# A fused conditional residual block on eight cores: the helper calls of all five engines laid out in another order

## The chip, the cores and the metric

One Trainium2 chip, all 8 of its cores, each with its own share of the batch and no exchange between them. The time is device microseconds of the slowest core. An execution starts all cores together, so one slow core sets the result.

## The reference, cut to what matters

The input is 32 sequences of 128 positions and 512 channels. Four blocks follow each other, each added to the residual.

```
x = x + (x @ W0[subject].T + b0[subject])
h = relu(x @ W1[lang] + b1[lang]);  y = x + h @ W2[lang] + b2[lang]
x = x + layernorm(y) * gamma[lang] + beta[lang]
ctx = causal_ema(x, tau_ctx)
g   = x * sigmoid([x, ctx] @ Wg.T + bg)
m   = 0.5 + sigmoid(gelu(x @ Wn1.T + bn1) @ wn2.T + bn2)      # 32 factors per position
temporal = sum over d of causal_ema(g * m[d], tau[d]) * softmax(blend)[d]
s   = gelu(x @ Wsoma.T + bsoma) * sigmoid(temporal @ Wtemp.T + btemp)
x = x + layernorm(s @ Wout.T) * gamma2 + beta2
x = x + zX * lap_x(x) + zY * lap_y(x) + zR * x * (1 - x)
```

The first two blocks pick their weights by an index of each sequence. The third runs 32 recurrences over time.

## The kernel before, in words

Each core has four sequences, numbered b = 0 to 3, each a tile of 128 positions (the partitions) by 512 channels. Two sequences make a pair p; the third block works on pairs, the others on single sequences.

*Front.* For a sequence, `l0(b, half)` multiplies the transposed input with a gathered table of weights in two halves. `x_plus_b0(b)` on POOL (GpSimd) adds the bias, `x1_row(b)` on DVE (VectorE) adds both, `x1_turn(b)` turns the tile on PE (TensorE), `hidden(b)` and `adapter(b)` are the two products of the adapter with `relu(b)` between them, and `y_row`, `y_stats`, `y_aggregate`, `centred`, `x2_row` on DVE with `rstd1(b)` on POOL are the layer norm. `spread_ln(b, part)` copies rows of gamma and beta to all partitions by a product on PE and `copy_ln` on ACT (ScalarE).

*Third block, per pair.* `gate_ctx`, `gate_x`, `soma_part`, `gate_part` and `project` are products against weights that are split into a high and a low part, three products for one, so that float32 precision is kept: `hi_part(matrix, a)` on ACT makes the high part of a quarter of a matrix, `lo_part(matrix, a)` on DVE (for `TEMP` on POOL) the low one. `ctx_sums` is the recurrence of the context on DVE. The 32 recurrences are done in chunks: `chunk_weights(p, n)` on PE makes weights, `chunk_terms(p, n)` on DVE multiplies, `add_terms(p, n)` on POOL adds (L459), ten numbers n in a row; `state`, `blend_state`, `spread_states`, `tn_copy`, `tn_turn` and `temporal` carry the state from chunk to chunk.

*End, per sequence.* `out_stats`, `out_aggregate`, `out_centred`, `x3_row` on DVE with `rstd2` on POOL are the last layer norm; `neighbours` (POOL), `square` (ACT), `lap` (PE), `lap_sum` and `final` (DVE) are the Laplacian; `store` on SP (SyncE) writes the result.

*What sets the order.* Nothing is scheduled by a tool. Every engine runs one straight list of helper calls, written by hand at the end of its block, and takes them strictly in that order. Each helper waits on semaphores for its inputs and for the buffers that it overwrites; while it waits, everything behind it on that engine waits as well. This holds for the transfers also: SP issues the loads of inputs and of the five matrices (`load_x`, `load_xT`, `load_matrix`, `load_wn1`, `load_gamma_beta`), POOL the gathers by index (`gather_w0`, `gather_w1`, `gather_ln`), and an issue stands in the list like any other call. Waits that matter below:

- `load_xT(b)` for b of 2 and 3 waits for both halves of `l0(b - 2)`; `load_matrix(SOMA)` for all low parts of WG_CTX; `load_matrix(TEMP)` for `l0(2)`, the bias sum of sequence 2 and the gather of W1 for sequence 3; `load_matrix(OUT)` for `l0(3)` and `x_plus_b0(3)`.
- `gather_w0(b, half)` for b of 2 and 3 waits for the same half of `l0(b - 2)`, since it overwrites its weights.
- `hi_part(matrix, 0)` waits for the matrix to land.
- `x2_hi(2)` waits for both `soma_part(0, .)`, `chunk_terms(p, n)` from n = 4 on for sums of `add_terms` two numbers back.

## Time and profile before

| what | us |
| --- | --- |
| median of 3 runs | 168.5 (167.98 to 175.58) |
| profiled execution, span of its slowest core | 165.9 |
| median less span | 2.6 |
| spans of the eight cores | 161.3 to 165.9 |
| PE, DVE, POOL, ACT busy in the slowest core | 136.2, 119.7, 93.8, 64.3 |

The span runs from the first to the last instruction of a core. The difference of 2.6 us to the timed median is what lies around the instructions, and is taken as unchanged. A line number in a row is the line of the kernel's file; where a helper is called many times, all its calls have one line.

### The profile page before, as it was taken

The numbers are of one execution on the slowest core, as the hardware profiler recorded it, in microseconds if no ns is written. First come the engines' busy times: TensorE is split into PE (matmuls) and PEld (weight loads), VectorE is DVE, ScalarE is ACT, GpSimd is POOL, SyncE is SP. The second block draws the span as 40 slices with busy tenths as digits, with TensorE's granted clock in tenths as the row PEclk, the third lists the DMA queues.
The fourth block names the chain that finished last, engine by engine and source line by source line (L and its number), as shares of the span: only waits on it lengthen the run. The fifth ranks groups of instructions, "written<-read, shape, count | busy, mean of one in ns | idle before, by whom it ended". The sixth has DMA issues, their size and how long they took to land.

```text
span 165.9 us, 2303 instructions; the slowest of 8 cores (161.3 to 165.9 us)
## 1 busy us (share of the span) xinstructions
PE 136.2 (82%) x796; PEld 104.3 (63%) x796; DVE 119.7 (72%) x211; ACT 64.3 (39%) x129; POOL 93.8 (57%) x117
## 2 busy tenths in 40 slices
PE   0934699769999968799699999999998998998470
PEld 0832346146459757789599878689886566966210
DVE  0007919996699999976953679196875898996783
ACT  4009465546451781350844431352240512361020
POOL 6375057946774505398999975085884300670390
PEclk9995589975899999999999999999999999999965
DMA  0899988997339789050000000000000000002003
GB/s 4 261 227 349 324 264 267 288 330 302 139 26 267 280 237 380 19 190 0 4 0 0 0 4 0 0 0 4 2 0 0 0 0 0 4 0 91 35 0 126
DMA packets 7438, 18.35 MB, mean 111 GB/s; under 512 B 866, under 2 KB 1378, under 8 KB 7428
## 3 DMA queue, kind: packets, MB, share of 16 engines
q1 hardware_dynamic: 5188, 9.18, 17.5%
q0 software_dynamic: 2048, 8.93, 17.0%
q10 hardware_dynamic: 192, 0.11, 0.3%
q8 instruction: 6, 0.10, 0.2%
q14 instruction: 4, 0.03, 0.1%
HBM read 17.17 MB, written 1.05 MB: 110 GB/s over the span
## 4 chain that ended last, share of the span: by engine, by line
PE 35%; DVE 26%; POOL 18%; issue 11%; DMA 6%; ACT 2%; DVEq 0%; POOLq 0%
PE bank L1283 8%; PE bank L1297 6%; PE bank L1430 6%; POOL work L459 6%; DMA w_land<-in_w_rows,rows_t 6%; PE bank L1466 4%; PE bank L1276 3%; DVE vj L947 3%; PE bank L1444 3%; DVE wg_r L861 2%; POOL wtemp_r L431 2%; DVE work L1039 2%; POOL w_land L326 2%; DVE work L1078 2%; POOL ln_land L400 2%
## 5 line engine op out<-in xcount | busy, mean ns | idle before, releaser
L1283 PE MATMUL bank<-x2h,wg_r 128*128 128x256 f32 x192 | 24.6, 284 | 3.4 <-DVE bank L994 1.9
L1283 PEld LDWEIGHTS bank<-x2h,wg_r 128*128 128x128 f32 x192 | 23.4, 188 | 4.8 <-DVE bank L994 2.0
L459 POOL TENSOR_TENSOR work<-work 128x448 f32<-128x448 f32 (+6 forms) x28 | 22.8, 814 | 3.6 <-DVE work L1039 1.5
L1297 PE MATMUL bank<-w_land,work 128*128 128x512 f32 x32 | 18.4, 723 | 2.3 <-DMA w_land<-in_w_rows,rows_t 2.3
L1039 DVE TENSOR_TENSOR work<-bank,work 128x512 f32<-128x512 f32 (+7 forms) x32 | 13.2, 450 | 7.7 <-POOL work L459 4.8
L411 POOL TENSOR_TENSOR work<-work,scal 128x1 f32<-128x1 f32 x8 | 2.5, 311 | 28.5 <-DVE work L1082 17.8
L1430 PE MATMUL bank<-gh,amath 128*128 128x512 f32 x48 | 13.3, 409 | 1.0 <-DVE work L1039 1.0
L326 POOL DMA_INDIRECT w_land<-in_w_rows,rows_t x8 | 8.2, 1030 | 9.3 <-PE bank L1297 7.1
L1050 DVE TENSOR_TENSOR w_land<-bank,blend_n 128x512 f32<-128x512 f32 x16 | 10.9, 689 | 3.4 <-PE bank L1430 3.4
L1297 PEld LDWEIGHTS bank<-w_land,work 128*128 128x128 f32 x32 | 7.0, 234 | 10.0 <-issue 10.0
L1466 PE MATMUL bank<-wout_r,x2h 128*128 128x512 f32 x48 | 12.2, 400 | 0.8 <-DVE work L1104 0.8
L1283 PE MATMUL bank<-th,wtemp_r 128*128 128x256 f32 x96 | 12.4, 285 | 0.0
L1283 PE MATMUL bank<-x2h,wsoma_r 128*128 128x256 f32 x96 | 12.1, 282 | 0.0
L1283 PEld LDWEIGHTS bank<-th,wtemp_r 128*128 128x128 f32 x96 | 11.6, 188 | 0.6 <-issue 0.5
L1283 PEld LDWEIGHTS bank<-x2h,wsoma_r 128*128 128x128 f32 x96 | 11.5, 188 | 0.0
L446 POOL TENSOR_TENSOR amath<-work,amath 128x512 fp32r<-128x512 f32 x4 | 5.2, 1292 | 11.0 <-ACT amath L659 11.0
L1276 PE MATMUL bank<-ident,work 128*128 128x128 f32 x48 | 7.5, 281 | 4.7 <-DVE work L953 2.2
L1430 PEld LDWEIGHTS bank<-gh,amath 128*128 128x128 f32 x48 | 8.3, 188 | 4.8 <-issue 1.3
L982 DVE TENSOR_TENSOR wtemp_r<-work,wtemp_r 2x512 fp32r<-2x512 f32 x3 | 2.0, 674 | 12.7 <-ACT wtemp_r L564 12.7
L1276 PEld LDWEIGHTS bank<-ident,work 128*128 128x128 f32 x48 | 5.4, 140 | 9.1 <-DVE work L953 4.4
L1466 PEld LDWEIGHTS bank<-wout_r,x2h 128*128 128x128 f32 x48 | 8.8, 188 | 3.1 <-issue 1.2
L1401 PE MATMUL bank<-ms,vj 128*128 128x256 f32 (+7 forms) x64 | 10.0, 279 | 0.7 <-DVE work L1039 0.7
(172 smaller groups left out, 295.6 us busy)
## 6 DMA issues: line engine op xcount, KB each, us to landing
work<-in_L_cond_Wg SPq DMA_DIRECT2D x2, 1024.0 KB, 12.8
work<-in_x SPq DMA_DIRECT2D x4, 256.0 KB, 8.0
work<-in_xT SPq DMA_DIRECT2D x4, 256.0 KB, 8.0
work<-in_L_cond_Wsoma SPq DMA_DIRECT2D x1, 1024.0 KB, 8.7
w_land<-in_L_cond_Wtemp SPq DMA_DIRECT2D x1, 1024.0 KB, 7.2
w_land<-in_L_cond_Wout SPq DMA_DIRECT2D x1, 1024.0 KB, 9.9
gamma_beta_t<-in_gamma_beta SPq DMA_DIRECT2D x1, 512.0 KB, 8.1
out<-work SPq DMA_DIRECT2D x2, 256.0 KB, 2.1
```

What stands on the lines that cost most here:

```text
L326: g_.indirect_dma_start(dst, None, table, bass.IndirectOffsetOnAxis(ap=rows_t[:, 0, b:b + 1], axis=0)).then_inc(S[f"w0_loaded_{b % 2}_{hal ...
L446: g_.tensor_tensor(amath[:, 1], amat, amath[:, 0].bitcast(f32), ALU.subtract).then_inc(S["amatlo_ready"], 1)
L459: g_.tensor_tensor(dst, dst, src, ALU.add).then_inc(S["acc_ready"], 1)
L947: v_.scalar_tensor_tensor(vj[lows, j], blend_n[lows, :], alpha_j[lows, j:j + 1], vj[lows, j].bitcast(f32), ALU.mult, ALU.subtract).then_in ...
L1039: ins = v_.tensor_tensor(dst, src, g_q[p][:, 2 * half:2 * half + 2, :, 0:width], ALU.mult)
L1050: v_.tensor_tensor(u[:, s_], RING[k % 2][:, :], blend_n[:, :], ALU.mult).then_inc(S["u_ready"], 1)
L1276: ins = nc.tensor.transpose(dst[:, a * P:(a + 1) * P], src[:, a * P:(a + 1) * P], ident[:, :])
L1283: ins = mm(dst, weight[:, w_part, first_block + a, o * P:(o + 1) * P], act[:, x_part, a], start=(not onto and a + w_part + x_part == 0), s ...
L1297: ins = mm(ROWS[b % 2][:, :], xT[:, b % 2, a], w0_land[:, b % 2, a * C:(a + 1) * C], start=(a == 0), stop=(a == CC - 1))
L1401: ins = mm(RING[n % 2][:, at_:at_ + 2 * width], vj[:, j, a * P:(a + 1) * P], ms[:, :, 0:width], start=True, stop=True)
L1430: ins = mm(RING[k % 2][:, :], amath[:, a_part, s_ * P:(s_ + 1) * P], gh[:, g_part], start=(a_part + g_part == 0), stop=(a_part == 1))
L1466: ins = mm(OUTS[r][:, :], sgh[:, x_part, a, r * T:(r + 1) * T], wout_r[:, w_part, a], start=(a + x_part + w_part == 0), stop=(a == CC - 1 ...
```

## The change

Each engine keeps its helper calls, and so its operations, buffers, transfers and waits; only their order in the list changes, in some 200 places. Cut to the places that are spoken of below, with `...` where lines are left out:

```diff
@@ SP @@
             load_row_ids()
             load_ids()
+            load_matrix(WG_CTX)
+            load_wn1()
+            load_xT(0)
             load_x(0)
             load_x(1)
-            load_xT(0)
-            load_matrix(WG_CTX)
             load_xT(1)
             load_xT(2)
-            load_wn1()
-            load_x(3)
+            load_xT(3)
             load_x(2)
-            load_xT(3)
             load_matrix(WG_X)
             load_matrix(SOMA)
+            load_x(3)
+            load_gamma_beta()
             load_matrix(TEMP)
-            load_gamma_beta()
             load_matrix(OUT)
+            store(0)
             store(1)
-            store(0)
...
@@ POOL @@
+            make_ln_pick()
             make_row_numbers()
-            make_ln_pick()
+            make_iotas()
             gather_ln_rows()
-            make_identity()
             table_rows()
-            make_iotas()
             gather_w0(0, 0)
             gather_w0(0, 1)
+            make_identity()
+            make_rows_mat()
             gather_w0(1, 0)
+            gather_w0(1, 1)
             gather_w1(0)
-            gather_w0(1, 1)
             gather_w1(1)
+            x_plus_b0(0)
             gather_w0(2, 0)
-            x_plus_b0(0)
...
-            make_rows_mat()
             state_weights(3)
+            x2_plus_beta(0)
             add_terms(1, 2)
...
             add_terms(1, 7)
+            x2_plus_beta(1)
             add_terms(1, 8)
...
             rstd2(2)
+            neighbours(2)
             rstd2(3)
-            neighbours(2)
             neighbours(3)
@@ ACT @@
+            load_consts()
+            logs()
+            hi_part(WG_CTX, 0)
             pick_ln()
-            load_consts()
+            mod_weights()
             ln_hi(0)
             ln_hi(1)
...
             mod_rows(0)
+            wg_tanh(0, 0)
+            hi_part(OUT, 0)
             x1_turned(3)
+            wg_tanh(0, 1)
             relu(3)
...
+            amat_hi(2)
             t_hi(0)
+            wg_tanh(1, 1)
             tn_copy(1)
-            wg_tanh(1, 1)
-            amat_hi(2)
             t_hi(1)
...
@@ DVE @@
-            lap_factors()
...
             temporal(0)
+            lap_factors()
...
+            lap_sum(0)
             soma_gate_lo(1, 0)
-            lap_sum(0)
-            final(0)
             lap_sum(1)
...
@@ PE @@
             warm_up(0)
+            warm_up(2)
+            blend_turn()
+            spread_ln(0, 0)
             warm_up(1)
-            blend_turn()
-            warm_up(2)
-            spread_ln(0, 0)
             spread_ln(0, 1)
             l0(0, 0)
+            blend_rows()
             l0(0, 1)
...
             state(3, 3)
+            project(0, 0)
+            spread_states(3)
             project(1, 0)
-            spread_states(3)
             tn_turn(3)
```

POOL in the front, after the gathers of sequences 0 and 1 (before). L326 is `gather_w0`, L333 `gather_w1`, L395 `x_plus_b0`, L400 `x1_plus_b2`, L405 `x1_plus_beta`.

```order
L333 DMA w_land<-in_w_rows,rows_t 128x1025
L326 DMA w_land<-in_w_rows,rows_t 128x1024
L395 TENSOR_TENSOR work<-work,w_land 128x512
L326 DMA w_land<-in_w_rows,rows_t 128x1536
L400 TENSOR_TENSOR ln_land<-ln_land,work 128x512
L326 DMA w_land<-in_w_rows,rows_t 128x1024
```

The same place now:

```order
L333 DMA w_land<-in_w_rows,rows_t 128x1025 x2
L395 TENSOR_TENSOR work<-work,w_land 128x512
L326 DMA w_land<-in_w_rows,rows_t 128x1024
L326 DMA w_land<-in_w_rows,rows_t 128x1536
L326 DMA w_land<-in_w_rows,rows_t 128x1024
L400 TENSOR_TENSOR ln_land<-ln_land,work 128x512
L395 TENSOR_TENSOR work<-work,w_land 128x512
```

The first bias sum has moved ahead of the gather that waits for `l0(0, 0)`, and three gathers now stand together behind it.

DVE from the copy of the blend rows (L937) to the first layer norm, before. L861 is `lo_part`, L947 `vj_lo_part`, L953 `x1_row`, L959 `y_row`, L866 `low_rows`.

```order
L937 COPY blend_n<-bank 128x512
L866 MEMSET lo_rows 32x1 x4
L861 SCALAR_TENSOR_TENSOR wg_r<-work,wg_r 128x512 x2
L947 SCALAR_TENSOR_TENSOR vj<-blend_n,prep,vj 64x512
L953 TENSOR_TENSOR work<-bank,work 128x512
L947 SCALAR_TENSOR_TENSOR vj<-blend_n,prep,vj 64x512
L861 SCALAR_TENSOR_TENSOR wg_r<-work,wg_r 128x512
L959 TENSOR_TENSOR work<-bank,ln_land 128x512
```

And now (L982 is `ln_lo(2)`, L942 `mod_weights`):

```order
L937 COPY blend_n<-bank 128x512
L982 TENSOR_TENSOR wtemp_r<-work,wtemp_r 2x512
L947 SCALAR_TENSOR_TENSOR vj<-blend_n,prep,vj 64x512
L953 TENSOR_TENSOR work<-bank,work 128x512
L942 TENSOR_TENSOR wn_r<-prep,wn_r 128x512
L947 SCALAR_TENSOR_TENSOR vj<-blend_n,prep,vj 64x512
L953 TENSOR_TENSOR work<-bank,work 128x512
L959 TENSOR_TENSOR work<-bank,ln_land 128x512
```

Both `x1_row(0)` and `x1_row(1)` now stand behind the blend copy, and three low parts of WG_CTX that stood ahead of the first `y_row` are gone from there.

PE from the first `gate_ctx` (L1283 with wg_r) to the first `soma_part` (wsoma_r), before. L1297 is `l0`, L1312 `hidden`, L1317 `adapter`, L1336 `mod`, L1276 a turn, L1341 `mod_turn`, L1401 `chunk_weights`. In the numbered banks 4 and 5 are the two halves of the gate.

```order
L1283 MATMUL bank5<-x2h,wg_r 128x256 x24
L1276 MATMUL bank1<-ident,work 128x128 x4
L1341 MATMUL bank2<-ident,work 128x128 x2
L1283 MATMUL bank4<-x2h,wg_r 128x256 x24
L1312 MATMUL bank1<-work,w1_land 128x128 x4
L1283 MATMUL bank5<-x2h,wg_r 128x256 x24
L1401 MATMUL bank6<-ms,vj 128x256 x2
L1317 MATMUL bank3<-w1_land,work 128x512
L1401 MATMUL bank7<-ms,vj 128x256 x2
L1283 MATMUL bank4<-x2h,wsoma_r 128x256 x24
```

And now:

```order
L1283 MATMUL bank4<-x2h,wg_r 128x256 x24
L1276 MATMUL bank1<-ident,work 128x128 x4
L1341 MATMUL bank2<-ident,work 128x128 x2
L1283 MATMUL bank5<-x2h,wg_r 128x256 x24
L1401 MATMUL bank6<-ms,vj 128x256 x2
L1283 MATMUL bank4<-x2h,wsoma_r 128x256 x24
L1312 MATMUL bank1<-work,w1_land 128x128 x4
L1401 MATMUL bank7<-ms,vj 128x256 x2
```

The products `hidden(3)` and `adapter(3)` have moved from between the parts of the gate to behind the first `soma_part`, and with them the second `chunk_weights`.

## Rows read from the trace of the kernel before

**Rows 1.** Cores view: span and mean granted clock of the slowest core.

```profile
core 7: 165.9 us, clock 0.926
```

**Rows 2.** Windows view: stretch, then busy time of the engines, clock, DMA share, GB/s.

```profile
25.00:71.00 46.00, 39.65 (x210) 28.03 (x210) 41.63 (x61) 23.09 (x48) 26.02 (x25) 0.93 0.72 230
83.00:110.00 27.00, 26.77 (x196) 22.97 (x196) 16.38 (x26) 10.57 (x23) 18.32 (x21) 1.00 0.00 1
```

**Rows 3.** Timeline of POOL and DVE in the front: start, us, line, releaser.

```profile
22.55 0.95 POOL L326 DMA_INDIRECT w_land<-in_w_rows,rows_t  x1 [7.10 <-PE bank L1297]
23.53 1.27 POOL L395 TENSOR_TENSOR work<-work,w_land 128x512 f32<-128x512 f32 x1
...
24.90 0.69 DVE L953 TENSOR_TENSOR work<-bank,work 128x512 f32<-128x512 f32 x1 [3.44 <-POOL work L395]
...
33.88 0.69 DVE L953 TENSOR_TENSOR work<-bank,work 128x512 f32<-128x512 f32 x1
...
36.97 0.68 DVE L959 TENSOR_TENSOR work<-bank,ln_land 128x512 f32<-128x512 f32 x1
...
43.37 0.69 DVE L959 TENSOR_TENSOR work<-bank,work 128x512 f32<-128x512 f32 x1 [1.50 <-PE bank L1317]
```

**Rows 4.** The start: a stretch of the windows view, then PE, ACT and POOL timelines.

```profile
16.00:20.00 4.00, 2.11 (x3) 1.11 (x4) 3.71 (x11) 1.89 (x4) 0.00 (x0) 0.50 1.04 327
...
9.71 1.16 PE L1495 MATMUL bank<-ident 128*128 128x128 f32 x8
...
17.89 7.44 PE L1297 MATMUL bank<-w_land,work 128*128 128x512 f32 x12 [2.28 <-DMA w_land<-in_w_rows,rows_t]
...
12.08 1.67 ACT L564 ACTIVATE wtemp_r<-work 2x512 fp32r<-2x512 f32 x3 [9.57 <-DMA work<-in_ln_rows,row_ids]
...
32.06 1.23 POOL L326 DMA_INDIRECT w_land<-in_w_rows,rows_t  x1 [0.16 <-issue]
```

**Rows 5.** DMA issues: transfer, queue, count, KB, us from issue to landing.

```profile
work<-in_L_cond_Wg SPq DMA_DIRECT2D x1, 1024.0 KB, 12.7
...
work<-in_L_cond_Wsoma SPq DMA_DIRECT2D x1, 1024.0 KB, 8.7
...
w_land<-in_L_cond_Wout SPq DMA_DIRECT2D x1, 1024.0 KB, 9.9
```

**Rows 6.** Timeline of PE from the first gate_ctx to the second soma_part.

```profile
49.63 3.11 PE L1283 MATMUL bank<-x2h,wg_r 128*128 128x256 f32 x24
...
64.50 1.05 PE L1312 MATMUL bank<-work,w_land 128*128 128x128 f32 x8
...
67.41 3.10 PE L1283 MATMUL bank<-x2h,wg_r 128*128 128x256 f32 x24 [1.86 <-DVE bank L994]
...
75.70 3.05 PE L1283 MATMUL bank<-x2h,wsoma_r 128*128 128x256 f32 x24
```

**Rows 7.** Timeline around the start of the second pair's sums, POOL and DVE.

```profile
108.32 1.29 POOL L446 TENSOR_TENSOR amath<-work,amath 128x512 fp32r<-128x512 f32 x1 [6.66 <-ACT amath L659]
108.35 1.82 DVE L1009 SCALAR_TENSOR_TENSOR work<-work 128x512 f32<-128x512 f32 x1
...
109.91 0.84 POOL L380 TENSOR_SCALAR_AFFINE_SELECT rows_mat<-rows_mat 128x128 f32<-128x128 f32 x2
...
113.48 1.17 POOL L459 TENSOR_TENSOR work<-work 128x448 f32<-128x448 f32 x1 [1.49 <-DVE work L1039]
```

**Rows 8.** Timeline of the end: PE and DVE.

```profile
134.40 1.57 PE L1466 MATMUL bank<-wout_r,x2h 128*128 128x512 f32 x6
...
148.24 1.02 DVE L1110 SCALAR_TENSOR_TENSOR w_land<-w_land,zt 128x512 f32<-128x512 f32 x1
...
158.12 1.03 POOL L468 TENSOR_TENSOR w_land<-w_land 128x510 f32<-128x510 f32 x1
...
158.24 1.46 DVE L1099 SCALAR_TENSOR_TENSOR w_land<-w_land,work 128x512 f32<-128x512 f32 x1
...
159.76 2.08 PE L1475 MATMUL bank<-w_land,lap_mat 128*128 128x512 f32 x2 [1.10 <-DVE w_land L1099]
```

289 lines of the change are left out of this document (140 added, 149 removed).

## Prediction

> **What bounds the kernel now.** I read the spans of the cores first, then the table by stretches, then the timelines of the stages in which an engine stands idle with work left, since an order can only win or lose there. The slowest core takes 165.9 us [rows 1]; the median of the runs is 168.5, so 2.6 us lie around the span, and I carry every term over one to one.
>
> Three stages have different limits. In the front, from 25 to 71 us, DVE is busy 41.6 of 46 us and PE 39.7 [rows 2]: both are nearly full, and DVE is the one whose results are waited for. From 83 to 110 PE is busy 26.8 of 27 us [rows 2]: an order can give nothing inside, it only passes on how early the stretch begins. After 110 a chain through POOL's sums, DVE and PE carries the end.
>
> The reader is to see one fault in the front. POOL sits 7.10 us on a gather that waits for `l0(0, 0)`, and only then does the first bias sum, 1.27 us, start at 23.53 [rows 3]. The gather that brings its data was issued before the one that started `l0(0, 0)` had landed, so the wait is mostly one of place: I let the data be there by 20. DVE's first `x1_row` waits 3.44 us for it. Then DVE comes to the second `x1_row` at 33.88, being in a run of low parts, and to the second `y_row` at 43.37 [rows 3].
>
> **The change, part by part.** Nothing is added or removed, so each term is a wait that goes or comes.
>
> *1. The start: 0 us, from -2 to +2.* What can start `l0(0, 0)` is its gather, which ended PE's wait at 17.89 [rows 4]. POOL now makes the row numbers' gather about 1 us sooner, since `make_iotas` is done while the indices are still under way, so the gather should land near 16.7 (an estimate, as are all times of the new order here). Ahead of `l0(0, 0)` on PE stand two `spread_ln` and a `warm_up`, and these now hang on a longer chain: ACT must first split a quarter of WG_CTX and the weights Wn1, whose transfers it now waits for. The old issue of WG_CTX took 12.7 us with three others ahead [rows 5]; in first place and 1.4 us sooner I let it land at 11.6, and Wn1 behind it at 13.5. Then come 0.9 us for Wn1, two `ln_hi` of 0.56 each (three took 1.67, [rows 4]), a low part of 0.67 on DVE, `spread_ln` 0.5 to 1.0, `warm_up` 1.16 [rows 4], `spread_ln` again: 18.0 to 19.2. That is 0.1 to 1.3 us later than now. Against this stands the clock. At 16 to 20 us the granted clock is 0.50, the 1.2 GHz level, after PE had done little from 10.9 on [rows 4]; twelve instructions of `l0` took 7.44 us there. The warm-ups now run from about 10.4, closer to `l0`. If PE is then at 2.4 GHz, the first four of the twelve, which I estimate at 3.8 us of the 7.44, give back up to half of that. I take the two as cancelling; the ends are the gate alone and the clock alone.
>
> The Trainium skill, "SBUF — State Buffer", section "SBUF: two separate sides", says that POOL cannot write the descriptors of a gather while DVE runs a wide float32 operation within SBUF. By it the six first gathers, which now fall together with DVE's exponents, would each be late by up to one such operation. The rows bear on it only loosely: a gather's issue took 0.95 us with DVE idle and 1.23 us with DVE busy [rows 3, 4]. At 0.28 us each the six would cost 1.7 us, which is inside the upper end of this term.
>
> *2. The front up to `gate_x(0, 1)`: -4 us there, -1.6 us after the next stretch.* The first bias sum moves ahead of the waiting gather: its end goes from 24.8 to about 21, so `x1_row(0)` now waits for `l0` alone, 1.2 us sooner. DVE then has fewer calls before the second `x1_row` (three low parts behind it), which comes when its bias sum is made, near 29 and not at 33.88. `adapter(0)`, `y_row(0)`, `adapter(1)`, `y_row(1)` follow at 30.5, 31.7, 34 and 35, by 0.69 us for each operation on DVE and 1.0 for an adapter, against 36.97 and 43.37 now [rows 3]. Two things take some of this back: `x2_row(0)` now stands behind `y_row(1)`, and `rstd1(0)` on POOL behind two gathers, so the first layer norm ends near 38, still before the second `y_row` of now. PE reaches the first `gate_ctx` near 46.7, against 49.63 [rows 6], and from there DVE's removed calls (`lap_factors` alone 2.6 us with its stalls) bring the second `gate_x` from 67.41 [rows 6] to 63.5. What hides the moved `lap_factors` is DVE's idle time from 83 to 110, 27 less 16.4 us [rows 2]; without it, it costs six small operations, 1.1 us.
>
> Then PE takes it back. Between `gate_x(0, 1)` and the second `soma_part` there is now more to do: `hidden(3)`, 1.05 us [rows 6], and `adapter(3)`, 1.0, were done in PE's idle time before 67.41 or just behind it, and the second `chunk_weights` stands behind `soma_part(0, 0)` and `hidden(3)`, so DVE's terms wait. By count, three products of 3.0, hidden, adapter, a turn and five chunk weights, the second `soma_part` begins near 74.1 and not at 75.70 [rows 6]: -1.6 us. The bounds: -4 if PE has slack there that I don't see, 0 if DVE's calls fall together with POOL's and stretch. The full stretch from 83 to 110 then passes the 1.6 us on.
>
> *3. The second pair: -1.7 us, from -3 to 0.* At 108.35 one DVE operation of 0.69 takes 1.82 us while POOL works at 1.29 beside it, and POOL's matrix for the Laplacian follows [rows 7]. In the new order `amat_hi(2)` stands ahead of `t_hi(0)`, so POOL's part is done some 6 us earlier, the matrix is made in the start (1.2 us of POOL there), and `wg_tanh(1, 1)` ahead of `tn_copy(1)` lets `gated(1, 1)` run in DVE's idle time. `add_terms(1, 2)`, now at 113.48 [rows 7], comes 3.3 us earlier instead of 1.6: -1.7. `x2_plus_beta(1)`, 1.3 us, now stands inside the row of sums, but behind the last one that DVE waits for; `x2_plus_beta(0)` is covered by POOL's wait of 1.49 us for DVE [rows 7], and costs up to its 1.3 us without it.
>
> The Trainium skill, same page, section "Who interferes with whom", calls this an exclusive lock between POOL and DVE when both read SBUF, taken by whichever starts first. By that rule this term is a matter of a few hundred ns in the start of two calls, and could be nothing. The 1.82 us row agrees with the rule.
>
> *4. The end: +0.8 us, from -1 to +2.5.* `project(1, 0)`, half of 1.57 us and more with its weights, say 1.4, now runs between `spread_states(3)` and `tn_turn(3)`; the copy on ACT hides 0.65 of it: +0.75. `final(0)`, 1.02 us [rows 8], no longer stands before `lap_sum(1)`, for which PE's last projections wait: -0.95. In the tail `neighbours(2)`, 1.03 and 0.64 us, stands before `rstd2(3)`, and the last statistics stand behind `x3_row(2)`: the last `x3_row` starts near 159.9 instead of 158.24, but without its stall of 0.7 (1.46 us against 0.75, [rows 8]), so `lap(3)`, 2.08 us [rows 8], starts 1.0 later: +1.0. SP's stores change places at no cost, since only the last one ends the run.
>
> The sum: 0 - 1.6 - 1.7 + 0.8 = -2.5 us, so 163.4 for the span and 166.0 for the time.
>
> **The rivals.**
>
> *A. The front's gain is kept.* PE absorbs the moved products, as PE has 6.3 us idle between 25 and 71 [rows 2], and the clock is up at the start: -1, -4, -1.7, +0.8 make -5.9, so 162.6. Against it: from `gate_x(0, 1)` on my count leaves PE no idle time.
>
> *B. The order does nothing.* The gate at the start costs its 1.3 us and the lock in the second pair its 1.7: the sum is +0.5, minus some of the front; 168.2. For it: DVE's total work is the same, and it was busy nine tenths of the front.
>
> *C. ACT stands on the transfer of OUT, slower.* `hi_part(OUT, 0)` is now right behind `wg_tanh(0, 0)`, ahead of `x1_turned(3)`, `wg_tanh(0, 1)` and `relu(3)`. OUT's issue waits for `x_plus_b0(3)`, hence for `load_x(3)`, which is now queued on SP behind SOMA, which waits for the last low part of WG_CTX. SOMA took 8.7 us and OUT 9.9 [rows 5]. If SOMA is issued at 50, x of sequence 3 is there at 60, OUT is issued at 62 and lands at 72; then `wg_tanh(0, 1)` is at 73 against 70.5 now (67.41 and 3.10, [rows 6]), the terms and the second `soma_part` come 2.5 us later than now, and with term 4 and a cold start (+0.8, +1.3) minus part of term 3 that is +3.5 us: 172. It decides from a landing of OUT later than 65, the end of `gate_x(0, 1)`; I expect 62 to 65, so it is close.
>
> **How the numbers follow.** A measurement of this kernel can tell about 2% from no change, 3.4 us: faster is below 165.1, slower above 171.9. The forecast, 164.0 to 168.0, gets 0.48; A, 160.5 to 164.0, 0.21; B 0.18; C 0.13, of which four fifths are over 171 or near it. Of the forecast's share 0.17 lies below 165.1, with A 0.38; slower by over 2% 0.11; the rest, 0.51, is within 2%. The time is that of the forecast. The range from 160.5 to 171.5 takes in A, B and the nearer part of C.
>
> **What would show it.** Right: POOL's first bias sum without a gather's wait before it; the second `y_row` before 38; the first `gate_ctx` near 47; the second `gate_x` near 63.5 and yet the second `soma_part` not before 73; the operation of L1009 at 0.7 in both calls of the second pair; `add_terms(1, 2)` near 110; the last `lap` a microsecond later after the last projection than now. Wrong: `l0(0, 0)` held by `spread_ln` past 19.5, which would shift everything; ACT idle before `hi_part(OUT, 0)` by more than 2 us; a granted clock of 0.5 beyond 30 us for more than 5 us; or a `soma_part` that keeps the whole gain.

## The result: 0.8% slower, and the profile after

The changed kernel takes 168.92 us in the median against 167.95 for the kernel before on the same chip (20 runs each), a ratio of 1.0084, 95% interval 1.0045 to 1.0123. (Ratios and mean spans here leave out runs in which a die was slowed as a whole.) The mean span over the eight cores is 164.5 us, against 163.2 for the kernel before in the next set of runs. Forecast were 166.0 us and a gain. The loss is small, under the 2% that the forecast took as its measure of a change, but its interval leaves out 1.

The cores view of the profile after, beside [rows 1]:

```profile
core 2: 167.1 us, clock 0.950
core 3: 163.8 us, clock 0.945
...
core 7: 161.6 us, clock 0.976
```

The windows view of core 2, columns as in [rows 2]:

```profile
16.00:20.00 4.00, 4.00 (x10) 2.23 (x10) 2.37 (x8) 3.96 (x9) 0.52 (x1) 1.00 0.99 358
25.00:71.00 46.00, 40.18 (x217) 28.13 (x216) 35.05 (x47) 21.98 (x44) 27.38 (x27) 0.96 0.78 241
83.00:110.00 27.00, 25.95 (x168) 22.51 (x168) 18.83 (x33) 8.91 (x20) 15.69 (x16) 0.89 0.00 1
```

DVE is relieved in the front (35.1 us busy, not 41.6), as meant, but from 83 to 110 the granted clock of this core is 0.89 where it was 1.00; on six of the other cores it is 1.00, on core 3 0.98. Over the whole span the clock went the other way: its median over the cores is 0.96, and was 0.93. Between 30 and 42 us every core of the kernel before stands at the lower level for 3 to 10 us (granted clock 0.57 to 0.86), and after it is 0.94 to 1.00. Core 7 before, then core 2 after:

```profile
30.00:42.00 12.00, 9.36 (x25) 5.04 (x25) 10.24 (x15) 6.97 (x13) 7.92 (x8) 0.74 0.88 303
...
30.00:42.00 12.00, 8.94 (x38) 5.12 (x37) 6.54 (x10) 4.50 (x9) 9.35 (x10) 0.96 0.97 321
```

To see where the time goes I read the start of one operation in each stage on all eight cores and took medians (e1 to e18 are the experiments below):

| start of, us | before | after | e1 | e6 | e10 | e13 | e18 |
|---|---|---|---|---|---|---|---|
| `l0(0, 0)` | 16.1 | 18.4 | 17.1 | 16.7 | 18.2 | 14.6 | 15.5 |
| `x1_row(1)` | 32.0 | 30.9 | 29.5 | 28.4 | 29.2 | 30.5 | 27.5 |
| `x2_row(0)` | 38.7 | 39.0 | 37.6 | 36.0 | 36.7 | 37.2 | 35.5 |
| `ctx_sums(0, 1)` | 63.1 | 62.3 | 61.0 | 61.8 | 60.4 | 62.1 | 59.6 |
| `chunk_terms(0, 1)` | 70.0 | 73.0 | 71.3 | 72.8 | 70.9 | 69.5 | 70.2 |
| `ctx_sums(1, 0)` | 84.1 | 86.1 | 84.3 | 86.1 | 84.4 | 83.6 | 83.6 |
| `ctx_sums(1, 1)` | 95.7 | 98.8 | 97.0 | 98.9 | 97.1 | 95.2 | 94.9 |
| `add_terms(1, 2)` | 111.2 | 112.2 | 110.4 | 112.3 | 110.5 | 108.9 | 109.2 |
| `blend_state(2, 0)` | 123.2 | 123.8 | 122.1 | 123.9 | 122.2 | 120.6 | 120.9 |
| `final(3)` | 160.2 | 161.2 | 159.2 | 161.1 | 159.5 | 159.0 | 158.9 |

From one row to the next, after less before: +2.2 at the start; -0.3 from `l0(0, 0)` to `ctx_sums(1, 0)`; -1.4 from there to `blend_state(2, 0)`; +0.3 to `final(3)`. The sum is +0.9, near the 0.97 us between the two medians of the runs.

Each column is one execution, and tenths between columns are not to be trusted. Four more profiles have the same start as the kernel before (e2, e12, e13, e17) and `l0(0, 0)` at 14.6 to 15.1; three more have that of the changed kernel (e3, e4, e7), at 18.4 to 19.4; six more that of e1, at 16.6 to 18.2. So the changed start is late by 2.2 us at the least.

The start on core 2, PE's timeline, then ACT's, against [rows 4]:

```profile
13.99 1.19 PE L1487 MATMUL bank<-wtemp_r 2*128 2x512 f32 x2 [1.36 <-DVE wtemp_r L982]
15.11 2.08 PE L1495 MATMUL bank<-ident 128*128 128x128 f32 x8
17.12 1.22 PE L1487 MATMUL bank<-wtemp_r 2*128 2x512 f32 x2
18.26 3.78 PE L1297 MATMUL bank<-w_land,work 128*128 128x512 f32 x4
...
11.79 0.63 ACT L729 ACTIVATE wn_r<-prep 128x512 fp32r<-128x512 f32 x1 [1.08 <-DMA prep<-in_L_cond_Wn]
12.52 1.13 ACT L564 ACTIVATE wtemp_r<-work 2x512 fp32r<-2x512 f32 x2
```

`l0(0, 0)` (L1297) waits for nothing before it on PE. ACT waits for Wn1, then come `ln_hi`, a low part, `spread_ln`, `warm_up(1)`, `spread_ln`: the chain of term 1. And PE was busy from 13.99 on, yet four products take 3.78 us (3.5 to 3.8 on all eight cores), where in e8 below they take 1.9 to 2.2: the pace of the lower level, 1.2 GHz. The clock of 1.00 in core 2's row for 16 to 20 us says nothing against it: this core's trace holds no record of the clock before 24 us, and the view counts a missing record as 1.00. Core 0's begins at 11.6 us:

```profile
16.00:20.00 4.00, 4.00 (x12) 2.61 (x12) 2.20 (x9) 3.95 (x8) 0.58 (x1) 0.50 0.99 351
```

The front on core 2, POOL's and DVE's timelines, against [rows 3]:

```profile
19.48 1.81 POOL L395 TENSOR_TENSOR work<-work,w_land 128x512 f32<-128x512 f32 x1 [4.82 <-DMA w_land<-in_w_rows,rows_t]
22.95 0.97 POOL L326 DMA_INDIRECT w_land<-in_w_rows,rows_t  x1 [1.66 <-PE bank L1297]
26.19 1.22 POOL L326 DMA_INDIRECT w_land<-in_w_rows,rows_t  x1 [2.27 <-issue]
...
29.98 1.26 POOL L395 TENSOR_TENSOR work<-work,w_land 128x512 f32<-128x512 f32 x1
...
31.35 0.69 DVE L953 TENSOR_TENSOR work<-bank,work 128x512 f32<-128x512 f32 x1 [3.97 <-POOL work L395]
...
38.12 0.69 DVE L959 TENSOR_TENSOR work<-bank,work 128x512 f32<-128x512 f32 x1 [2.37 <-issue]
...
39.51 1.63 DVE L978 SCALAR_TENSOR_TENSOR work<-work,ln_land 128x512 f32<-128x512 f32 x1
```

The first bias sum no longer stands behind a gather, but the second is at 29.98, behind three gathers and a sum, and DVE waits 3.97 us for it. Then `x2_row(0)` (L978) stands behind `y_row(1)`. PE, behind it, against [rows 6]:

```profile
41.20 1.11 PE L1276 MATMUL bank<-ident,work 128*128 128x128 f32 x4 [2.38 <-DVE work L978]
42.10 3.11 PE L1297 MATMUL bank<-w_land,work 128*128 128x512 f32 x4
...
50.63 3.08 PE L1283 MATMUL bank<-x2h,wg_r 128*128 128x256 f32 x24
...
64.22 3.07 PE L1283 MATMUL bank<-x2h,wg_r 128*128 128x256 f32 x24
...
71.99 1.05 PE L1312 MATMUL bank<-work,w_land 128*128 128x128 f32 x8
...
75.65 3.05 PE L1283 MATMUL bank<-x2h,wsoma_r 128*128 128x256 f32 x24
```

The first `gate_ctx` is at 50.63, where it was 49.63; the second `gate_x` at 64.22 instead of 67.41; the second `soma_part` at 75.65, where it was 75.70. But these are single cores, and that of [rows 6] is the latest of the eight before. In the medians the first `gate_ctx` goes from 47.6 to 48.9, the second `gate_x` from 64.4 to 63.6, and the second `soma_part` from 72.6 to 75.2. Note the four products of 3.11 us behind a wait of 2.38.

DVE and POOL on core 2 around the second pair, against [rows 7]:

```profile
64.07 3.41 DVE L861 SCALAR_TENSOR_TENSOR wsoma_r<-work,wsoma_r 128x512 fp32r<-128x512 f32 x1
...
99.27 2.50 DVE L861 SCALAR_TENSOR_TENSOR wout_r<-w_land,wout_r 128x512 fp32r<-128x512 f32 x2
101.69 1.22 DVE L994 TENSOR_TENSOR_SCAN bank<-ctx_decay,bank 128x512 f32<-128x512 f32 x1
...
105.76 0.68 DVE L1009 SCALAR_TENSOR_TENSOR work<-work 128x512 f32<-128x512 f32 x1
...
109.51 1.76 DVE L1009 SCALAR_TENSOR_TENSOR work<-work 128x512 f32<-128x512 f32 x1
...
108.99 1.73 POOL L425 TENSOR_TENSOR work<-work,gamma_beta_t 128x512 f32<-128x512 f32 x1
...
115.08 1.15 POOL L459 TENSOR_TENSOR work<-work 128x448 f32<-128x448 f32 x1 [4.36 <-DVE work L1039]
```

`gated(1, 1)` has begun at 106.6 in the median (106.0 before) although `ctx_sums(1, 1)` is 3.1 us later than before: the pair is shorter. But the operation itself is not. The two rows of L1009 are `gated(1, 0)`, 0.68 us, and `gated(1, 1)`, 1.76 us, and on all eight cores it is so; before they took 0.68 and 1.82. POOL's low part is gone from beside the second one, and `x2_plus_beta(0)` (L425) stands there in its place. And two low parts of OUT, 2.50 us, now run straight into that `ctx_sums(1, 1)`. The first row is `lo_part(SOMA, 2)`: 0.68 us on every core before, it took 1.4 to 3.4 us on all eight cores, beside POOL's low part of TEMP and state weights.

The end on core 2, DVE, POOL and PE, against [rows 8]:

```profile
157.95 0.69 DVE L1078 BATCH_NORM_STATS2 work<-bank 128x6 f32<-128x512 f32 x1
...
160.21 0.75 DVE L1099 SCALAR_TENSOR_TENSOR w_land<-w_land,work 128x512 f32<-128x512 f32 x1
...
158.11 1.04 POOL L468 TENSOR_TENSOR w_land<-w_land 128x510 f32<-128x510 f32 x1 [0.92 <-DVE w_land L1099]
...
161.01 2.07 PE L1475 MATMUL bank<-w_land,lap_mat 128*128 128x512 f32 x2 [1.80 <-DVE w_land L1099]
```

### The profile page after: what moved, and what is told of

The parts are those of the page before. It is cut to its first block, busy times and chain, and to the rows that moved or that the text cites. A ratio compares the mean times of both kernels' runs of the same rounds, so it can differ in the third digit from the quotient of the medians.

```text
span 167.1 us, 2304 instructions; the slowest of 8 cores (161.6 to 167.1 us)
## 1 busy us (share of the span) xinstructions
PE 139.3 (83%) x796; PEld 107.4 (64%) x796; DVE 117.0 (70%) x211; ACT 64.9 (39%) x129; POOL 92.9 (56%) x117
## 3 DMA queue, kind: packets, MB, share of 16 engines
HBM read 17.17 MB, written 1.05 MB: 109 GB/s over the span
## 4 chain that ended last, share of the span: by engine, by line
PE 51%; DVE 26%; issue 6%; DMA 6%; POOL 4%; ACT 4%; SPq 1%; DVEq 0%; POOLq 0%; ACTq 0%
PE bank L1283 19%; PE bank L1466 6%; DMA prep<-in_L_cond_Wn 6%; PE bank L1297 5%; PE bank L1430 4%; PE bank L1276 3%; DVE vj L947 3%; PE bank L1401 3%; DVE wsoma_r L861 3%; DVE w_land L1050 2%; DVE work L978 2%; PE bank L1444 2%; PE bank L1475 2%; DVE wg_r L861 2%; DVE bank L994 2%
## 5 line engine op out<-in xcount | busy, mean ns | idle before, releaser
L1283 PE MATMUL bank<-x2h,wg_r 128*128 128x256 f32 x192 | 27.2, 302 | 0.5 <-DVE x2h L988 0.5
L1283 PEld LDWEIGHTS bank<-x2h,wg_r 128*128 128x128 f32 x192 | 25.6, 206 | 2.3 <-DVE x2h L988 1.5
L459 POOL TENSOR_TENSOR work<-work 128x448 f32<-128x448 f32 (+6 forms) x28 | 21.6, 770 | 8.5 <-DVE work L1039 6.6
L1297 PE MATMUL bank<-w_land,work 128*128 128x512 f32 x32 | 18.7, 720 | 0.0
L411 POOL TENSOR_TENSOR work<-work,scal 128x1 f32<-128x1 f32 x8 | 2.0, 250 | 20.4 <-DVE work L1082 17.7
L1283 PE MATMUL bank<-th,wtemp_r 128*128 128x256 f32 x96 | 13.0, 289 | 0.0
L1283 PE MATMUL bank<-x2h,wsoma_r 128*128 128x256 f32 x96 | 12.2, 283 | 0.7 <-DVE wsoma_r L861 0.7
L1495 PE MATMUL bank<-ident 128*128 128x128 f32 x24 | 5.9, 434 | 8.3 <-POOL ident L356 8.3
L1283 PEld LDWEIGHTS bank<-th,wtemp_r 128*128 128x128 f32 x96 | 11.8, 188 | 1.0 <-issue 1.0
L395 POOL TENSOR_TENSOR work<-work,w_land 128x512 f32<-128x512 f32 x4 | 6.2, 1540 | 10.7 <-DMA work<-in_x 5.9
L1283 PEld LDWEIGHTS bank<-x2h,wsoma_r 128*128 128x128 f32 x96 | 11.5, 188 | 0.9 <-DVE wsoma_r L861 0.9
L1276 PE MATMUL bank<-ident,work 128*128 128x128 f32 x48 | 8.1, 293 | 4.6 <-DVE work L978 3.6
L1297 PEld LDWEIGHTS bank<-w_land,work 128*128 128x128 f32 x32 | 7.0, 238 | 7.0 <-issue 7.0
L326 POOL DMA_INDIRECT w_land<-in_w_rows,rows_t x8 | 8.2, 1027 | 5.9 <-issue 3.6
L1495 PEld LDWEIGHTS bank<-ident 128*128 128x128 f32 x24 | 5.3, 329 | 8.9 <-POOL ident L356 8.3
L1276 PEld LDWEIGHTS bank<-ident,work 128*128 128x128 f32 x48 | 5.7, 147 | 8.1 <-DVE work L978 4.6
## 6 DMA issues: line engine op xcount, KB each, us to landing
work<-in_x SPq DMA_DIRECT2D x4, 256.0 KB, 10.3
```

The costliest lines, as they stand in the source:

```text
L326: g_.indirect_dma_start(dst, None, table, bass.IndirectOffsetOnAxis(ap=rows_t[:, 0, b:b + 1], axis=0)).then_inc(S[f"w0_loaded_{b % 2}_{hal ...
L395: g_.tensor_tensor(xs[:, b], xs[:, b], w0_land[:, b % 2, CC * C:(CC + 1) * C], ALU.add).then_inc(S["xb0_ready"], 1)
L459: g_.tensor_tensor(dst, dst, src, ALU.add).then_inc(S["acc_ready"], 1)
L1276: ins = nc.tensor.transpose(dst[:, a * P:(a + 1) * P], src[:, a * P:(a + 1) * P], ident[:, :])
L1283: ins = mm(dst, weight[:, w_part, first_block + a, o * P:(o + 1) * P], act[:, x_part, a], start=(not onto and a + w_part + x_part == 0), s ...
L1297: ins = mm(ROWS[b % 2][:, :], xT[:, b % 2, a], w0_land[:, b % 2, a * C:(a + 1) * C], start=(a == 0), stop=(a == CC - 1))
```

## The experiments

**First, one suspected fault each.** e1_start takes `l0(0, 0)` out of the chain behind Wn1:

```diff
 ACT         pick_ln()
-            mod_weights()
             ln_hi(0)
             ln_hi(1)
+            mod_weights()
 PE          warm_up(2)
+            warm_up(1)
             blend_turn()
             spread_ln(0, 0)
-            warm_up(1)
             spread_ln(0, 1)
```

> The changed kernel with the start's chain shortened: the third warm-up stands ahead of both spreads of the layer norm's rows on PE, and Wn1 is split on ACT behind the two first ln_hi. Theory S (the start is what the change lost): in the changed kernel the first l0 begins at 18.3 us in the median core, 2.2 us later than before, held by the transfer of Wn1 (0.9 us of ACT behind it) and by 2.0 us of warm-up between the two spreads; with both out of the way it begins when its gather lands, near 16.9, x1_row(0) comes 1.2 to 2 us sooner, and the end with it, so the kernel is 0.5 to 1.2 us faster than the changed one and about level with the kernel before. Theory M (the front is bounded further on, by PE and DVE from 40 us on, and what the start wins is lost there): x1_row(0) comes as much sooner, but the first chunk_terms stays within 0.5 us of the changed kernel's 69.7, and so does the end.

Measured: 167.89 us in the median, ratio to before 1.0086 (1.0046 to 1.0126); mean span 163.9 against 164.5 in the changed kernel. `l0(0, 0)` begins at 17.1, now at the landing of its gather; about half of the excess was this chain (1.3 of 2.2 us at `l0`). The rest of the start is the gather itself. The ratio shows nothing of the gain (it was 1.0084), so what the chain costs at the end is not shown by this run alone.

e2_bias_first, on the kernel before: `x_plus_b0(0)` ahead of `gather_w0(2, 0)`, term 2's fault of place alone.

> The kernel before with a single move: x_plus_b0(0) ahead of the gather that waits for l0(0, 0). Theory of the prediction: the wait of one of place cost 1.2 us at x1_row(0), and the front passes it on; x1_row(0) goes from 23.0 to 21.8 in the median core, and the end comes 0.5 to 1.2 us sooner. Rival: DVE and the second sequence bound the front, x1_row(1) stays at 32.0 within 0.3 us, and the time does not change within 0.3 us.

No ratio came of it: two runs are left, 166.4 and 164.5 us, with a mean span of 161.8, below every other kernel here, which two runs are too few to rest on. In its profile the bias sum starts when its data lands, at 16.9 to 19.4 us, so the wait was one of place, as the prediction had it. Counted on each core from its own `l0(0, 0)`, `x1_row(0)` begins after 5.4 to 6.7 us, where it was 6.7 to 7.0; in the median this is 0.8 us sooner, and `x1_row(1)` is 0.8 sooner too. Of `ctx_sums(1, 0)` nothing can be said: it scatters from 64.7 to 69.0 us behind `l0(0, 0)`. Inconclusive for the time; the fault of place is worth 0.8 us at `x1_row(0)`, not 1.2.

e3_weights_first, on the changed kernel: `chunk_weights(0, 1)` ahead of `soma_part(0, 0)`.

> The changed kernel with chunk_weights(0, 1), 0.4 us, ahead of soma_part(0, 0) on PE. Theory P (DVE's and POOL's terms are late because these weights stand behind 4 us of products): chunk_terms(0, 1) moves from 73.0 to about 70.5 in the median core, add_terms(0, 2) stays bounded by chunk_terms(0, 2) and gains at most 0.5, and the time gains 0 to 0.5 us, since POOL's sums of the first pair end level with before already. Rival (the chunk terms carry the stretch from 70 to 83): the end gains 1 us or more.

1.0121 (1.0041 to 1.02), mean span 164.6: no gain, though `chunk_terms(0, 1)` came 1.2 us sooner behind `l0(0, 0)`. The place of these weights isn't the middle's limit.

e4_tail, on the changed kernel: `neighbours(2)` behind `rstd2(3)`, DVE's last twelve calls as before.

> The changed kernel with the tail's order of before on DVE and POOL: both statistics first, rstd2(3) ahead of neighbours(2). Theory T: the changed tail costs 1.5 us between the statistics of sequence 2 and the last x3_row (5.0 us against 3.7 in the median core), so x3_row(3) comes 1.3 us sooner and the time is 0.8 to 1.4 us shorter, level with the kernel before. Rival: the last Laplacian product waits for something else (PE's clock, the bank), x3_row(3) comes sooner and the end gains less than 0.4 us.

1.0061 (1.0013 to 1.011), mean span 164.2. From the last pair's first statistics to `final(3)`, core by core: 8.1 us, 8.5 after and 8.1 before. The end costs 0.4 and this gives it back.

**Then whole stages.** e5_loads_as_before is e1 with SP's loads in the old order, and with ACT's and DVE's first split of WG_CTX and rows of mod where they were:

```diff
 SP          load_ids()
-            load_matrix(WG_CTX)
-            load_wn1()
-            load_xT(0)
             load_x(0)
             load_x(1)
+            load_xT(0)
+            load_matrix(WG_CTX)
```

> e1_start with the start's loads and the first steps on their results placed as in the kernel before: the loads of WG_CTX and Wn1 go behind those of x and x^T again, ScalarE forms hi_part(WG_CTX, 0) behind copy_ln(0, 1) and the rows of mod behind x2_hi(0), VectorE lo_part(WG_CTX, 0) and its rows of mod where they stood before. In e1_start l0(0, 0) began at 17.1 us in the median core, at the landing of gather (0, 0), which was issued at 5 us and took 11.8; in the kernel before the gather issued at 8.35 took 9.4 and l0 began at 16.1. Theory (the two big loads put first, 655 KB of them, delay the gather through the shared 16 DMA engines): the gather lands at 15 to 16, l0(0, 0) begins 1.0 to 2.0 us earlier than in e1_start (15.1 to 16.1), and the end comes as much earlier, mean span over the cores 162.0 to 163.0 against 163.9 in e1_start, ratio to before 0.993 to 1.0. Rival (the gather's landing is set by its own descriptors and not by what is queued beside it): l0 begins at 17 as in e1_start and the time stays at 163.9, ratio 1.008. Second rival: l0 is early, but gather (0, 1), at 19.4, or the half-rate TensorE takes it back; then x1_row(0) starts at 24 as in e1_start.

`l0(0, 0)` begins at 15.8, 1.3 us sooner: the theory's first half. But the kernel is slower, 1.0197 (1.013 to 1.0264). `x2_row(0)` is 0.4 us sooner than in e1, `x2_lo(1)` behind it 2.4 later. The windows view shows what came with it: seven of eight cores run PE at the lower level for 3 to 10 us between 38 and 56 (the length of the stretch times twice what the granted clock lacks of 1.00).

e6_front is e1 with the two late places of the front mended:

```diff
 POOL        gather_w0(2, 0)
+            x_plus_b0(1)
...
+            rstd1(0)
             x1_plus_beta(1)
-            rstd1(0)
 DVE         x2_row(0)
+            y_row(1)
```

> e1_start with the front's two late places mended: GpSimd's x_plus_b0(1) behind gather_w0(2, 0) again and rstd1(0) ahead of x1_plus_beta(1), VectorE's y_row(1) behind x2_row(0). In e1_start x1_row(1) began at 29.5 us, y_row(0) at 31.8 and x2_row(0) at 37.6 in the median core, although y_row(1) came 3.6 us earlier than before. Theory (the front lost its gain because y_row(1) and the gathers' descriptors stand ahead of the chain to x2_row(0)): x2_row(0) begins at 35.5 to 36.2, and the row chain passes 1.0 to 1.5 us of it on to chunk_turn(1, 0) and the end, mean span 162.5 to 163.0, ratio to before 0.996 to 1.0. Rival (the front is bound by landing gathers and by TensorE at half rate, so that an earlier row waits later): x2_row(0) earlier by over 1 us, but ctx_sums(0, 0) and chunk_turn(1, 0) within 0.5 us of e1_start, span 163.9, ratio 1.008.

Again the row chain did as expected (`x2_row(0)` 1.7 us sooner) and nothing came of it: 1.0222 (1.0137 to 1.0307). Five cores were at the lower level for 3 to 7 us; they took 17.4 us from `x2_row(0)` to `ctx_sums(0, 0)`, the other three 15.7 (medians).

e7_pair_undone puts the second pair of the changed kernel back: ACT's `wg_tanh(1, 1)` and `amat_hi(2)` behind `tn_copy(1)`, DVE's `gated(1, 1)` behind `temporal(1)`, POOL's matrix ahead of `state_weights(3)`.

> The changed kernel with its second pair's order on ScalarE, VectorE and GpSimd as before: wg_tanh(1, 1) and amat_hi(2) behind tn_copy(1), gated(1, 1) behind temporal(1), make_rows_mat ahead of state_weights(3). The profile after had ctx_sums(1, 1) to add_terms(1, 2) in 13.4 us against 15.4 before, though the end kept little of it. Theory (the pair's gain is real and reaches the end): this stretch takes 15.0 to 15.6 again, and the kernel is 1.0 to 2.0 us slower than the changed one, ratio to before 1.013 to 1.020. Rival (the gain only makes up what the later chunk_turn(1, 1) cost, so the GpSimd sums behind it set the time): the stretch longer by 2 us but the end within 0.5 us of the changed kernel, ratio 1.005 to 1.011.

1.0307 (1.0203 to 1.0411) from two runs, mean span 167.1, so 2.6 more than the changed kernel. From `ctx_sums(1, 1)` to `add_terms(1, 2)` it took 14.8 us against 13.4 after and 15.4 before. The pair's new order pays, by this stretch 1.4 us; in the profile `l0(0, 0)` was also 1.0 us later than after, which the edit does not touch.

e8_two_more_warm_ups is e1 with `warm_up(3)` and `warm_up(0)` ahead of `l0(0, 0)`.

> e1_start with two more warm-up groups, warm_up(3) and warm_up(0), right ahead of l0(0, 0) on TensorE; they add matmuls whose result nobody reads. In e1_start TensorE waits 0.4 to 2.3 us for gather (0, 0) and l0's first four matmuls then take 3.7 us, in which full rate would be 1.9. Theory (TensorE is slow there because it came in from a wait): l0(0, 0)'s four take 1.9 to 2.4 us, x1_row(0) starts 0.5 to 1.5 us earlier than in e1_start at 24.1, and the span is up to 1.0 us shorter, 163.0 to 163.9. Rival (the rate comes back only later, whatever stands in front, and the added groups only push l0 back): l0(0, 0) begins 0.5 to 2.0 us later, its four still take 3.7, and the span is longer by as much, 164.4 to 165.9.

Both were half right: the four products took 1.9 to 2.2 us on every core, 3.3 and more on six of e1's; but they began 1.3 later, so their end came only 0.3 sooner. 1.0149 (1.0061 to 1.0236).

**Then PE's level.** The theory by now: each gain makes PE wait in a new place, it falls to the lower level behind the wait, and the gain is gone. e10_front_kept_warm is e6 with unread products in those waits:

```diff
+            def keep_warm(groups):
+                pe.wait_ge(S["blend_copied"], 1)
+                for part in range(groups):
+                    warm_up(part)
...
+            keep_warm(1)
             x2_turn(0)
             l0(2, 1)
+            keep_warm(2)
             x1_turn(2)
+            keep_warm(1)
             hidden(2)
```

> e6_front with 16 matmuls whose result nobody reads, in the three waits in which TensorE stood idle between 37 and 46 us: one group of four ahead of x2_turn(0), two ahead of x1_turn(2), one ahead of hidden(2). e6_front had x2_row(0) 1.7 us earlier than e1_start, but five of its eight cores ran TensorE at half rate for 3.5 to 6.7 us between 40 and 56 us, and the gain was gone at x2_lo(1). Theory (the half rate follows the idle waits): no core, or one, is below full rate from 40 to 56 us, x2_lo(1) comes at 45.2 to 46.2 against 47.1 in e6_front and 46.6 in e1_start, chunk_turn(1, 0) at 83.5 to 84.5, and the mean span is 162.3 to 163.4, ratio to before 0.993 to 1.002. Rival (the half rate comes whatever TensorE does in these waits): half rate for 1.5 us or more in the mean of the cores, and mean span 164.3 or more. Second rival: full rate, but ctx_sums(0, 0) waits for VectorE or GpSimd as in e1_start and the mean span stays within 0.4 of 163.9.

PE's timeline on core 3, first of e6, then of e10:

```profile
44.30 1.17 PE L1312 MATMUL bank<-work,w_land 128*128 128x128 f32 x8 [2.26 <-ACT work L583]
45.30 1.03 PE L1276 MATMUL bank<-ident,work 128*128 128x128 f32 x4
46.12 3.18 PE L1297 MATMUL bank<-w_land,work 128*128 128x512 f32 x4
```

```profile
41.44 1.06 PE L1495 MATMUL bank<-ident 128*128 128x128 f32 x8
42.33 1.12 PE L1312 MATMUL bank<-work,w_land 128*128 128x128 f32 x8
43.29 0.60 PE L1276 MATMUL bank<-ident,work 128*128 128x128 f32 x4
43.73 1.88 PE L1297 MATMUL bank<-w_land,work 128*128 128x512 f32 x4
```

No core is below the upper level from 40 to 56 us; 0.9978 (0.9922 to 1.0034), mean span 163.4 against 164.5 in e6. Adding work made it faster, with intervals that don't overlap. The control, e11_kept_warm (e1 with such groups, 4, 1, 1):

> e1_start with the same kind of matmuls in the same three waits, four groups ahead of x2_turn(0), one ahead of x1_turn(2), one ahead of hidden(2); the control to e10. The profile of e1_start shows two cores below full rate between 40 and 56 us (3.5 and 1.3 us), that of the changed kernel two (3.5 each), e3_weights_first four. Theory: no core is below full rate there, the slowest cores come in, and the median time falls by 0.3 to 1.0 us against e1_start (ratio to before 1.001 to 1.006, mean span 163.4 to 163.9). Rival (the half rate is an accident of few cores and costs nothing on the path): ratio 1.008 as in e1_start, mean span 163.9.

Level kept on all cores there, but 1.0028 (0.9963 to 1.0092), an interval that overlaps e1's, and mean span 164.5, not below e1's 163.9. No gain is shown where only two cores had fallen; and four groups are more than the wait: 3.73 us on core 1, where e1 waits 2.34.

e9_out_lo_behind is e1 with `lo_part(OUT, 1)` and `(OUT, 2)` behind `chunk_terms(1, 4)`; e16_out_lo_kept_warm adds three groups ahead of `spread_states(2)`.

> e1_start with VectorE's lo_part(OUT, 1) and lo_part(OUT, 2) behind chunk_terms(1, 4), as in the kernel before; the change had put them right ahead of ctx_sums(1, 1). In the profile after, core 2, the two take 2.50 us at 99.27 us and ctx_sums(1, 1) follows at 101.69 with no wait, and from ctx_sums(1, 0) to ctx_sums(1, 1) it is 12.7 us in the median core against 11.6 before. Theory (VectorE has become the bound ahead of ctx_sums(1, 1)): this stretch falls back to 11.6 to 11.9 us, and the end comes 0.6 to 1.1 us earlier than in e1_start, mean span 162.8 to 163.3, ratio to before 0.998 to 1.003. Rival (TensorE's gate_ctx(1, 1) or the GpSimd sums of the first pair set it): ctx_sums(1, 1) waits for TensorE at 12.3 us or later and the mean span stays at 163.9, ratio 1.006 to 1.010.

> e9_out_lo_behind with the three groups of unread matmuls ahead of spread_states(2) alone. e9 had ctx_sums(1, 1) 1.1 us earlier than e1, and add_terms(1, 2) 0.3, but six of eight cores ran at half rate for 3.5 us behind 124 us and the span was 0.9 us longer than e1's. Theory: no half rate from 110 to 135 us and mean span 163.4 to 163.8 (0.1 to 0.5 below e1's 163.9, about 1.2 below e9's 164.8), ratio to before 1.002 to 1.006. Rival (the half rate in e9 was chance of that run): e9's and e16's spans alike, 164.8, ratio 1.008 to 1.012.

e9's `ctx_sums(1, 1)` comes 1.1 us sooner, as the theory had it. But no gain at the end: mean span 164.8 (two runs), and six cores at the lower level from 124 on. e16 has none there, mean span 164.2, 1.0024 (0.9964 to 1.0085). From `blend_state(2, 0)` to `(3, 3)`: 9.95 us on the two cores of e9 that kept the upper level, 11.3 on its other six, 10.6 with the cover of e16, against 9.25 in the changed kernel. So even at the upper level the move costs 0.7: the three low parts of OUT now take 3.24 us in a row among DVE's `chunk_terms`, where one of 1.08 stood, and the last sum ends 28.4 us behind `ctx_sums(1, 1)` instead of 26.6.

e12_before_with_pair is the other way round: the kernel before, with only the changed kernel's second pair, from `gate_ctx(1, 1)` to `tn_turn(3)` on all engines. e13_pair_kept_warm adds the same three groups:

```diff
+            def keep_warm_late(groups):
+                pe.wait_ge(S["y_ready"], NB)
+                for _ in range(4 * groups):
+                    mm(OUTS[0][:, 0:P], ident[:, :], ident[:, :], start=True, stop=True)
...
             state(2, 3)
+            keep_warm_late(3)
             spread_states(2)
```

> The kernel before with only the second pair's order of the changed one, from gate_ctx(1, 1), ctx_sums(1, 1) and tn_copy(0) on to tn_turn(3), temporal_lo(3) and t_hi(3); start, front, first pair and the end behind out_stats(0) stand as before, and lo_part(OUT, 1) and (OUT, 2) stay behind chunk_terms(1, 4). Theory (the second pair's new order is the part of the change that pays, 2 us from ctx_sums(1, 1) to add_terms(1, 2), and the rest of the change costs more than it brings): add_terms(1, 2) at 109.0 to 109.6 against 111.15 before, and the mean span 161.2 to 162.2 against 163.2, ratio to before 0.985 to 0.994. Rival (the pair's gain exists only where chunk_turn(1, 1) comes late, as in the changed kernel, or is lost at the end): add_terms(1, 2) earlier, but mean span 162.9 to 163.4, ratio 0.998 to 1.002.

> e12_before_with_pair with three groups of four unread matmuls ahead of spread_states(2), where TensorE waits 1.9 to 2.1 us for VectorE's g_lo(3) and, in the profiles of e9 and e12, falls to half rate behind it in five and four of eight cores. e12 had add_terms(1, 2) 1.6 us earlier than before and blend_state(2, 0) 2.0 us earlier, and at blend_state(3, 3) the gain was 0.1 us late. Theory (the half rate in 124 to 132 us eats the gain): at most one core below full rate from 110 to 135 us, blend_state(3, 3) at 130.6 to 131.4 against 132.3 before, mean span 161.0 to 162.2 against 163.2 to 163.5 before, ratio to before 0.982 to 0.992. Rival (the state stretch is held by something else): ratio 0.995 to 1.0 as in e12.

e12: 0.9954 (0.9867 to 1.004). `add_terms(1, 2)` 1.6 and `blend_state(2, 0)` 2.0 us sooner than before, `blend_state(3, 3)` 0.1 later. (1.0 of the 1.6 and the 2.0 is its earlier `l0(0, 0)`; from `ctx_sums(1, 1)` to `add_terms(1, 2)` it is 13.7 us against 15.4.) Where it goes, on PE of core 4, in e9, which has the same wait, and in e13:

```profile
126.88 1.06 PE L1444 MATMUL bank<-w_land,spread 128*32 128x512 f32 x8 [1.92 <-DVE gh L1013]
127.88 2.69 PE L1430 MATMUL bank<-gh,amath 128*128 128x512 f32 x6
130.37 1.05 PE L1276 MATMUL bank<-ident,work 128*128 128x128 f32 x4
```

```profile
125.09 2.84 PE L1513 MATMUL bank<-ident 128*128 128x128 f32 x24
127.86 1.06 PE L1444 MATMUL bank<-w_land,spread 128*32 128x512 f32 x8
128.86 1.66 PE L1430 MATMUL bank<-gh,amath 128*128 128x512 f32 x6
130.35 0.60 PE L1276 MATMUL bank<-ident,work 128*128 128x128 f32 x4
```

e13: no core below the upper level there; 0.9954 again but now 0.9913 to 0.9995, 166.96 us in the median, mean span 162.6 against 163.4 before. A gain against the kernel before, though less than expected; against e12 the ratio shows none. In the stretch the groups bring 1.0 us where the level was lost and cost 0.5 on cores that had kept it, and at 10.6 us it stays longer than the 9.1 before. In the kernel before `project(0, 0)` filled this wait (0.17 us are left of it); the change had moved it behind `state(3, 3)`. Yet in the changed kernel and in e1 the wait is 1.56 us on every core and none falls; at 1.91 us in e9 six cores fell, at 2.11 in e12 four.

**Everything together.** e14_all_mended is the changed kernel with e1, e6, e10, e9, e16 and e4; e15_all_and_loads adds e5's loads.

> The changed kernel with all mended places together: start of e1, front of e6, kept warm as in e10, lo_part(OUT, 1) and (2) as in e9, three groups of unread matmuls ahead of spread_states(2), end of e4. From e10 (mean span 163.4, before 163.5 on the same chip) the sum is -1.1 for the OUT parts, if the half rate behind 124 us stays away, and -0.4 for the end. Theory (the terms add once TensorE keeps its rate): mean span 161.5 to 162.3, ratio to before 0.984 to 0.993. Rival (the stretch behind add_terms(1, 2) is held by the GpSimd sums, which the OUT parts do not touch): 163.0, ratio 0.995 to 0.998.

> e14 with the loads of the start in the order before, as in e5. In e5 l0(0, 0) began at 15.8 us against 17.1 in e1, but TensorE then ran at half rate for 4.8 us in the mean of the cores from 40 to 56 us. Theory (with TensorE kept busy in the front's waits the earlier start is kept): l0(0, 0) at 15.5 to 16.2, no half rate from 40 to 56 us, mean span 0.5 to 1.3 us below e14's. Rival (gather (0, 1) and GpSimd's later gathers bound the front, so the earlier l0(0, 0) waits at x1_row(1)): mean span within 0.3 us of e14's.

Neither gains: 1.0016 (0.9975 to 1.0056) and 0.9995 (0.9939 to 1.0052). The level held where groups stood and fell elsewhere: in e14 five cores between 56 and 76 us, in e15 six between 76 and 92. Both expectations of the sum failed. e18_after_all_warm adds to e15 the waits that remain in the middle; e17_pair_all_warm does so to e13:

```diff
+            keep_warm(1)
             gate_x(0, 1)
+            keep_warm(2)
             chunk_weights(0, 0)
...
+            keep_warm_late(2)
             x2_turn(3)
...
+            keep_warm_late(1)
             gate_ctx(1, 0)
```

> e15_all_and_loads with unread matmuls in four more waits: one group ahead of gate_x(0, 1), two ahead of chunk_weights(0, 0), two ahead of x2_turn(3), one ahead of gate_ctx(1, 0). e15 had l0(0, 0) at 15.25 us and x2_row(0) at 36.2, the earliest of all variants, and the 3.8 us at half rate from 76 to 110 us in the mean of its cores that followed its waits of 1.2 and 0.7 us at 80 us; its mean span was 163.5. Theory (the half rate is the last place where the gain is lost): under 1 us at half rate between 56 and 110 us in the mean of the cores, ctx_sums(1, 0) at 83.5 to 84.3 against 85.2, mean span 162.2 to 163.0, ratio to before 0.989 to 0.996. Rival (the middle is held by VectorE and GpSimd at its new order): mean span 163.3 or more, ratio 0.998 to 1.002.

> e13_pair_kept_warm with unread matmuls in three more waits of TensorE: two groups of four ahead of gate_x(0, 0), three ahead of gate_x(0, 1), three ahead of x2_turn(3). In e13 TensorE waited 1.0 to 1.6, 1.9 and 2.35 us there, and four of eight cores ran at half rate for 3.6 us behind the second of them, where gate_x(0, 1) took 4.62 us instead of 3.07. Theory: no core below full rate between 56 and 76 us, and mean span 161.8 to 162.4 against 162.6 in e13, ratio to before 0.988 to 0.994. Rival (the half-rate gate_x is hidden behind VectorE, or the added matmuls push back as much as they bring): mean span 162.6 or more, ratio 0.995 to 1.0.

PE on core 6, e15, then e18:

```profile
80.45 0.66 PE L1276 MATMUL bank<-ident,work 128*128 128x128 f32 x4 [1.22 <-DVE work L978]
81.12 0.67 PE L1401 MATMUL bank<-ms,vj 128*128 128x160 f32 x4
82.52 5.49 PE L1283 MATMUL bank<-x2h,wg_r 128*128 128x256 f32 x24 [0.73 <-DVE x2h L988]
```

```profile
78.86 0.60 PE L1276 MATMUL bank<-ident,work 128*128 128x128 f32 x4
79.22 0.63 PE L1401 MATMUL bank<-ms,vj 128*128 128x160 f32 x4
79.68 1.12 PE L1518 MATMUL bank<-ident 128*128 128x128 f32 x8
80.88 3.09 PE L1283 MATMUL bank<-x2h,wg_r 128*128 128x256 f32 x24
```

A product of 3.09 us takes 5.49 behind waits of 1.22 and 0.73. In e18 no core is below the upper level from 56 to 135 us (one is, from 46 to 49), and it has the lowest ratio of the study, clear of the changed kernel's: 166.64 us in the median, 0.9924 (0.9874 to 0.9974), mean span 162.9 against 163.8 for the kernel before in the same call. Its interval still overlaps e15's a little. e17 is inconclusive: one run is left, mean span 163.9.

## Why the prediction was wrong, step by step

*Term 1, the start, is the step that failed.* I took the longer chain and a warmer PE as cancelling, 0 us. `l0(0, 0)` came 2.2 us later in the median core (18.4 against 16.1), and its four products took 3.5 to 3.8 us as before, so the clock gave nothing back. Two things hid this from me. The 17.89 of [rows 4], which I set the chain against, is the latest of the eight cores; the others begin from 14.4 on. And my 18.0 to 19.2 for the chain's end was met by luck: Wn1 was there at 11.8 and not 13.5, but `warm_up(1)` took 2.08 us and not 1.16, and the two `spread_ln` 2.4 together.

What I had not priced is the gather beside the chain. It was issued at 5.0 us and landed at 16.8 on core 2. In the kernel before, four cores issued it at about 5.8 and four at about 8.3, and on the earlier four `l0` began at 14.4 to 15.8. e5 shows whose doing it is: issued at 5.1 as in e1, with the old order of loads, `l0` began at 15.8 and not 17.1. So the two big loads put first delay the gather; e1 and e5 show it as 1.3 us each for the chain and the loads, by the medians of all profiles 1.0 and 2.0. That the start shifts everything was on my list of what would make it wrong (past 19.5); it was 18.4, and by the stages enough. What the late start costs at the end is the least sure part: by the sum of the stages all of it, but no single run shows it (e1's ratio stays, e5's is worse).

On the rule about POOL's descriptors, from the Trainium skill, "SBUF — State Buffer", section "SBUF: two separate sides": of the first six gathers' issues two stand out, at 1.20 and 1.23 us against 0.94 with DVE idle, both beside DVE. This agrees with it in sign and makes half a microsecond, not 1.7. (A third, 1.05 us, is the first, which took 1.06 before too.)

*Term 2, the front: the direction held, its size did not.* Counted from `l0(0, 0)`, the second `y_row` came 5.9 us sooner, the second `gate_x` 3.0 (predicted 4), `ctx_sums(0, 1)` 3.1; the first `gate_ctx` only 1.0, where I had 3. PE took back 2.8 by `ctx_sums(1, 0)` (predicted 2.4). What was left is 0.3, not 1.6, and even that came with a stretch at the lower level gone that the front before had on every core, which nothing in my sum held. Two things ate into it. `x1_row(1)` waited for a bias sum at 29.98 behind three gathers, which I had read as "near 29" for the row itself. And `lo_part(SOMA, 2)` was stretched beside POOL, ahead of `mod_split(0)`: from `ctx_sums(0, 1)` to `gated(0, 0)` it took 5.0 us instead of 3.6. I read this last one from the rows; no run takes it away. The first bias sum was a fault of place, but a smaller one than the 1.2 us priced (e2: 0.8).

*Term 3, the second pair: the size was near, half of the reason was wrong.* -1.4 by the table, predicted -1.7; e7 and e12 show it from both sides. What held is the order: `gated(1, 1)` begins 7.8 us behind `ctx_sums(1, 1)` and not 10.3. What did not is the 1.1 us that I took from its 1.82: it still takes 1.76, beside `x2_plus_beta(0)`, which I had called covered. I had also not priced that `lo_part(OUT, 1)` and `(OUT, 2)` hold `ctx_sums(1, 1)` by 1.1 us; moving them back brings it there, but nothing at the end (e9).

*Term 4, the end: right in sign.* +0.3, predicted +0.8; the last lap, as listed, starts later behind the statistics, and e4 gives 0.4 us back.

*The rivals.* A didn't happen: PE's idle time did not absorb the products. B is nearest in its time (168.2), but not in its reason: the order moved much. Its sum was also counted wrongly: the +0.5 already held the front's -1.6, so it stood for 169.0. C's cause was there, barely: ACT stood 1.38 us ahead of `hi_part(OUT, 0)`, at 66.9.

*What neither forecast nor rivals had* is that PE's level depends on the order all through. Behind waits in a changed place it fell on two cores of the changed kernel at 41 to 45 us and two at 81 to 89; core 2, which sets the time of the profiled run, has both. There the stretch from `x2_row(3)` to `blend_state(0, 0)` took 14.7 us and 12.1 on cores that kept it; `x2_row(0)` to `ctx_sums(0, 0)` 16.0 against 15.0. That is 3.6 us on core 2. But it does not by itself make the changed kernel slower than the kernel before: from 22 to 130 us its eight cores spend 18 us at the lower level in sum, those of the kernel before 68, 56 of it from 30 to 42. (Falls in its middle cost two of its cores 1.3 us.) Where it counts is in what a mended order brings. Only e10 against e6 shows it beyond the intervals; e18 against e15 points the same way, e16 against e9 rests on two runs, and e13's ratio is that of e12.

## What to carry to other kernels

A new order of the same work moves waits, and a wait on TensorE is not only its own length: waits of 1 to 2 us were followed, on some cores and not on others, by 3.5 us or more at half rate that cost 1 to 2.6 us. So look, on every core, at the granted clock in the stretch behind each place where TensorE newly waits, before judging an order by its chain; and if it falls, fill the wait with independent products (or with real ones, as `project(0, 0)` did here). Load for the first product first, even if something else is needed soon: with two big transfers issued first, a gather issued at the same 5.1 us let the first product begin 1.3 us later (e1 against e5). And before setting a forecast against one core's row, look where that core stands among the eight: the start was read from the latest one.

## What the runs showed of the hardware that I had not expected

- The same order at two levels: `gate_ctx`'s 24 products in 3.09 and 5.49 us; which cores fell changed from kernel to kernel (six, four, none of eight at one place). The length of the wait in front did not settle it: 1.56 us on sixteen cores without a fall, 1.9 to 2.1 us on sixteen others with ten.
- A mere order of calls took the lower level out of the front: 3 to 10 us of it on every core between 30 and 42 us before, none on six cores after and under 1.5 us on the other two.
- One DVE low part took 3.41 us instead of 0.68. Its row begins at 64.07, while POOL was issuing a gather (to 64.35); POOL's operations of 1.30 and 1.28 us follow from 64.38 to 66.93, and DVE's ends 0.55 us behind them. The Trainium skill, "SBUF — State Buffer", section "Who interferes with whom", has whichever of the two starts first hold the other off; four of eight cores show 3.41 exactly, as if POOL's second operation got in ahead of DVE too.
